# Second attention: values three slots behind the scores, and an output stage that runs tile by tile over four pairs of PSUM banks

**Trace summary.** One profiled execution on the slowest core, in us unless ns is written; L12 is line 12 of the kernel. 1 busy time (PEld: TensorE's weight loads), 2 busy tenths in 40 slices (PEclk: granted clock), 3 DMA queues, 4 the chain that ended last, 5 costly groups with the idle time before them and its releaser, 6 DMA issues.

```text
span 2604.3 us, 29710 instructions; the slowest of 8 cores (2519.4 to 2604.3 us)
## 1 busy us (share of the span) xinstructions
PE 1663.2 (64%) x9067; PEld 718.2 (28%) x9067; DVE 1330.7 (51%) x1889; ACT 1180.6 (45%) x1773; POOL 298.0 (11%) x312
## 2 busy tenths in 40 slices
PE   0674766566667845877755777777776445978830
PEld 0232212111212231455532321111112131545510
DVE  1543566656666772333328644545556872323334
ACT  0564688868888411111101287887883320111100
POOL 1001000000000005111212100000003405111113
PEclk9896888788888967988976977888898657988965
DMA  6051369920000004399994231111110005599977
GB/s 169 0 186 24 53 73 111 108 41 13 5 1 1 1 33 175 118 319 328 332 247 159 82 73 43 39 49 49 49 33 1 0 34 186 162 323 320 315 253 258
DMA packets 84777, 310.31 MB, mean 119 GB/s; under 512 B 10512, under 2 KB 13072, under 8 KB 71634
## 3 DMA queue, kind: packets, MB, share of 16 engines
q0 software_dynamic: 37008, 181.85, 28.1%
q1 hardware_dynamic: 45314, 118.18, 13.5%
q10 hardware_dynamic: 2304, 8.39, 1.0%
HBM read 257.82 MB, written 104.40 MB: 139 GB/s over the span
## 4 chain that ended last, share of the span: by engine, by line
PE 40%; DMA 16%; DVE 15%; issue 13%; ACT 10%; another core or an unknown queue 3%; SPq 1%; POOL 0%; DVEq 0%; ACTq 0%; POOLq 0%
DMA arA<-xs 10%; PE psB L755 7%; PE psA L790 4%; PE psA L876 4%; ACT arC L1232 3%; PE psB L1040 3%; PE psB L890 3%; DMA arD<-ys,posu 3%; PE psA L951 2%; PE psB L790 2%; PE psB L849 2%; DVE arD L1674 2%; PE psA L835 2%; PE psA L1019 2%
## 5 line engine op out<-in xcount | busy, mean ns | idle before, releaser
L1232 ACT ACTIVATE arC<-psA 128x1024 bf16<-128x1024 f32 (+1 forms) x320 | 276.8, 896 | 80.9 <-PE psA L1019 61.7
L1674 DVE TENSOR_TENSOR arD<-arC,arA 128x1024 bf16<-128x1024 bf16 (+1 forms) x320 | 192.6, 611 | 223.7 <-ACT arC L1232 187.6
L1187 ACT ACTIVATE arA<-psA,b1all 128x256 bf16<-128x256 f32 x184 | 77.2, 471 | 439.4 <-PE psA L876 434.0
L790 PE MATMUL psA<-arA 64*128 64x512 bf16 x684 | 180.6, 435 | 120.5 <-ACT arD L1158 120.5
L1040 PE MATMUL psB<-arD,arC 128*128 128x512 bf16 (+3 forms) x640 | 203.1, 404 | 59.1 <-DVE arD L1674 56.5
L1570 DVE COPY arA<-psB 128x1024 f32<-128x1024 f32 x92 | 112.7, 1225 | 224.1 <-PE psB L890 219.8
L1158 ACT ACTIVATE arD<-psA 128x1024 bf16<-128x1024 f32 x171 | 175.1, 1024 | 106.6 <-PE psA L790 80.4
L755 PE MATMUL psB<-xnT,arC 128*128 128x512 bf16 x768 | 194.1, 401 | 39.2 <-DMA arC<-w_inT_t 39.2
L1423 DVE TENSOR_REDUCE Sa<-xn_tok 128x1 f32<-128x1024 f32 x128 | 156.0, 1219 | 88.6 <-ACT xn_tok L1164 88.6
L1019 PE MATMUL psA<-arA,arC 64*128 64x512 bf16 (+3 forms) x640 | 130.3, 402 | 60.3 <-ACT arC L1232 57.9
L1423 DVE TENSOR_REDUCE Sa<-arC 128x1 f32<-128x1024 f32 x128 | 155.1, 1211 | 18.9 <-ACT arC L1164 18.9
(11 more groups left out here) (302 smaller groups left out, 2807.3 us busy)
## 6 DMA issues: line engine op xcount, KB each, us to landing
ys<-arA SPq DMA_DIRECT2D x92, 512.0 KB
arA<-xs SPq DMA_DIRECT2D x46, 512.0 KB
w_b<-W_t POOLq DMA_DIRECT2D x2, 8192.0 KB, 126.8
xs<-arC SPq DMA_DIRECT2D x1, 11776.0 KB, 39.2
stream<-x ACTq DMA_DIRECT2D x16, 512.0 KB, 15.8
arA<-tbl SPq DMA_DIRECT2D x8, 1024.0 KB, 5.6
out<-stream SPq DMA_DIRECT2D x16, 512.0 KB, 3.9
arC<-w_inT_t POOLq DMA_DIRECT2D x24, 256.0 KB, 7.8
```

The costliest lines, as they stand in the source:

```text
L790: mm = e.matmul(abank(2 * v + h)[:, ts(mc, 512)], qkb[hs, p % 2, 0, ts(qt)], qkb[hs, p % 2, 1, ts(2 * half + mc, 512)], start=True, stop=True)
L1232: e.activation(ering[:, r % 3, :, a:512], sbank(n)[:, :, a:512], AF.Exp, bias=-CSTAB, scale=0.125).then_inc(sm["b_exp"], 1)
L1674: e.tensor_tensor(pring[:, r % 4, :, a:512], ering[:, r % 3, :, a:512], ebv(g, x0, 512 - a), Alu.mult).then_inc(sm["b_mul"], 1)
```

**Timings so far.**

- time, median of 3 runs: 2601.12 us (2598.16 to 2637.97)
- the profiled execution's own time: 2606.99 us
- its span (slowest core, core 2): 2604.3 us
- mean granted clock, cores 0 to 3 and 4 to 7: 0.821 and 0.833
- second attention, first to last values matmul: 1503.8 to 1951.2 us
- output stage, last values to last add to the stream: 1951.4 to 2083.6 us
- busy in the whole span: PE 64%, DVE 51%, ACT 45%, POOL 11%
- one ScalarE pass over 128x1024 of PSUM in the output stage: 1.02 us, and 0.20 us to read its sum
- 32 matmuls of 512 columns of the output stage, at 1963.98 us: 7.07 us
- the same line's weight loads one after another, from 1955.71 us: every 0.43 us

**Reference program.**

```python
x = x + attn_a(layernorm(x))
x = x + ffn(layernorm(x))          # 8 experts, top 2, and a shared one
x = x + attn_b(layernorm(x))       # the change acts here
x = x + ffn(layernorm(x))

def attn_b(x):                     # 16 query heads of 64, ONE key/value head
    xn = layernorm(x, ln_g, ln_b)
    q = heads(xn @ Wq) * 64 ** -0.5
    k, v = split(xn @ Wkv)         # a null key and value are put in front
    sim = q @ k.T + position_bias  # causal
    out = softmax(sim) @ v
    return layernorm(out @ Wo, out_ln_g, out_ln_b)
```

**Change tried.** The values run three slots behind the scores. The output stage goes one row tile at a time through four pairs of banks. The first tiles no longer wait for the last group. The two passes of the layer norm's end that are left on VectorE cover 1024 columns each: (y - mean) * gain, then that times the reciprocal deviation plus the stream. The shift (out_ln_b) is added to the stream beforehand, inside the attention, one tile in each of groups 8 to 23. GpSimd has no arithmetic left here.

```diff
+    def ybank(lt):
+        return (psA, psB)[lt % 4 // 2][:, ts(lt % 2, 1024)]
 # tensor
-        for n in range(SLOT0[NGEN] + 2):
+        for n in range(SLOT0[NGEN] + 3):
             if n < SLOT0[NGEN]:
                 g, t, r = SLOTS[n]
                 scores(g, n, t)
-            if n >= 2:
-                g, t, r = SLOTS[n - 2]
-                values(g, n - 2, t, r)
+            if n >= 3:
+                g, t, r = SLOTS[n - 3]
+                values(g, n - 3, t, r)
...
-        e.wait_ge(sm["b_norm"], NGEN)
-        for sub in range(8):
-            pset = psA if sub % 2 == 0 else psB
+        for lt in range(NLT):
+            e.wait_ge(sm["b_norm"], (24, 24, NGEN - 1, NGEN)[min(lt, 3)])
+            if lt >= 4:
+                e.wait_ge(sm["b_onorm"], lt - 3)
             for i in range(8):
-                for b in range(4):
-                    if i == 0 and sub >= 2 and b % 2 == 0:
-                        e.wait_ge(sm["b_res"], ((sub - 2) * 2 + b // 2) * 2 + 2)
-                    mm = e.matmul(pset[:, ts(b, 512)],
-                                  optT[:, i, ts(sub * 2 + b // 2)],
-                                  wores[:, i, ts(b % 2, 512)],
+                for dc in range(2):
+                    mm = e.matmul(ybank(lt)[:, ts(dc, 512)],
+                                  optT[:, i, ts(lt)],
+                                  wores[:, i, ts(dc, 512)],
                                   start=(i == 0), stop=(i == 7))
             mm.then_inc(sm["b_oproj"], 1)
 # scalar: the two sums of tile lt, then the reciprocal deviation of tile lt - 1
+            e.activation(biased[:, 0:1024], ybank(lt), AF.Identity,
+                         scale=1.0 / 1024.0, accum_out=onrm[:, lt, 0:1]
                          ).then_inc(sm["b_sumsq"], 1)
...
+            e.activation(biased[:, 1024:2048], ybank(lt), AF.Square,
+                         accum_out=onrm[:, lt, 1:2]
+                         ).then_inc(sm["b_sumsq"], 1)
+            if lt > 0:
+                rstd(lt - 1)
 # vector, inside the attention, at t == 3 of a group
+                    if 8 <= g < 8 + NLT:
+                        o = stream[:, g - 8, :]
+                        e.tensor_tensor(o, o, outb_b, Alu.add
+                                        ).then_inc(sm["b_rb"], 1)
                     output(g - 1)
 # vector, output stage
+            e.scalar_tensor_tensor(yw, ybank(lt), onrm[:, lt, 0:1], outg_b,
+                                   op0=Alu.subtract, op1=Alu.mult
+                                   ).then_inc(sm["b_onorm"], 1)
+            if lt + 1 < NLT:
+                variance(lt + 1)      # two passes over 128x1
...
+            e.scalar_tensor_tensor(stream[:, lt, :], yw, onrm[:, lt, 2:3],
+                                   stream[:, lt, :], op0=Alu.mult,
+                                   op1=Alu.add).then_inc(sm["b_res"], 1)
 # gpsimd
-        for lt in range(NLT):
-            e.tensor_tensor(yw[:, 512:1024], ..., outg_b[:, 512:1024], Alu.mult)
-            e.tensor_tensor(yw[:, 512:1024], ..., outb_b[:, 512:1024], Alu.add)
```

More of the change, by code:

```diff
@@ L102, in build_nc @@
         "b_kev", "b_lnd", "b_mul", "b_norm", "b_nullz", "b_onorm", "b_oproj",
-        "b_proj", "b_qev", "b_qk", "b_rb", "b_rec", "b_res", "b_rg",
-        "b_rlb", "b_rlg", "b_rstd", "b_sumsq", "b_var", "b_vev", "b_vlog",
+        "b_proj", "b_qev", "b_qk", "b_rb", "b_rec", "b_res",
+        "b_rstd", "b_sumsq", "b_var", "b_vev", "b_vlog",
         "b_vmm", "b_vones", "b_vrev", "b_wscaled", "c_ones", "c_rs",
@@ L173, in build_nc @@
     lnmv = sbuf("lnmv", [128, 16, 2], F32)
+    onrm = lnb.ap().rearrange("p a b -> p (a b)").rearrange(
+        "p (a b) -> p a b", b=4)
     Sa = sbuf("Sa", [128, 2, 64], F32)
@@ L507, in sync_ffn @@
     def sync_ffn(e, f):
-        e.wait_ge(sm["a_res" if f == 0 else "b_res"], 32)
+        e.wait_ge(sm["a_res" if f == 0 else "b_res"], 32 if f == 0 else 16)
         e.wait_ge(sm["d_ffn_cast"], 64)
@@ L643, in gpsimd_attn_b @@
                     ).then_inc(sm["d_outln"], 16)
-        e.wait_ge(sm["d_outln"], 32)
-        for lt in range(NLT):
[L647 to L655, removed]
     def tensor_prog(e):
@@ L1237, in scalar_attn_b, with rstd @@
         reciprocals(NGEN - 1)
+        def rstd(lt):
+            e.wait_ge(sm["b_var"], 2 * lt + 2)
+            e.activation(onrm[:, lt, 3:4], onrm[:, lt, 2:3], AF.Ln,
+                         bias=epsb[:], scale=1.0).then_inc(sm["b_vlog"], 1)
+            e.wait_ge(sm["b_vlog"], lt + 1)
+            e.activation(onrm[:, lt, 2:3], onrm[:, lt, 3:4], AF.Exp,
+                         scale=-0.5).then_inc(sm["b_rstd"], 1)
         for lt in range(NLT):
-            sub, j = lt // 2, lt % 2
-            pset = psA if sub % 2 == 0 else psB
-            e.wait_ge(sm["b_oproj"], sub + 1)
+            e.wait_ge(sm["b_oproj"], lt + 1)
             if lt > 0:
[L1244 to L1249, removed]
-                         ).then_inc(sm["b_sumsq"], 1)
[L1251 to L1256, removed]
+                e.wait_ge(sm["b_sumsq"], 2 * lt - 1)
+            e.activation(biased[:, 0:1024], ybank(lt), AF.Identity,
+                         scale=1.0 / 1024.0, accum_out=onrm[:, lt, 0:1]
+                         ).then_inc(sm["b_sumsq"], 1)
+            if lt > 0:
+                e.wait_ge(sm["b_sumsq"], 2 * lt)
+            e.activation(biased[:, 1024:2048], ybank(lt), AF.Square,
+                         accum_out=onrm[:, lt, 1:2]
+                         ).then_inc(sm["b_sumsq"], 1)
+            if lt > 0:
+                rstd(lt - 1)
+        rstd(NLT - 1)
     def vector_prog(e):
@@ L1678, in vector_attn_b @@
                 if g >= 1 and t == 3:
+                    if 8 <= g < 8 + NLT:
+                        o = stream[:, g - 8, :]
+                        e.wait_ge(sm["d_outln"], 32)
+                        e.tensor_tensor(o, o, outb_b, Alu.add
+                                        ).then_inc(sm["b_rb"], 1)
                     output(g - 1)
@@ L1681, in vector_attn_b @@
         e.wait_ge(sm["d_outln"], 32)
-        for lt in range(NLT):
[L1683 to L1693, removed]
-            e.wait_ge(sm["b_rstd"], lt + 1)
[L1695 to L1710, removed]
@@ new lines, in variance @@
+        def variance(lt):
+            o = onrm[:, lt, :]
+            e.wait_ge(sm["b_sumsq"], 2 * lt + 2)
+            e.tensor_tensor(o[:, 3:4], o[:, 0:1], o[:, 0:1], Alu.mult
+                            ).then_inc(sm["b_var"], 1)
+            e.wait_ge(sm["b_var"], 2 * lt + 1)
+            e.scalar_tensor_tensor(o[:, 2:3], o[:, 1:2], 1.0 / 1024.0,
+                                   o[:, 3:4], op0=Alu.mult, op1=Alu.subtract
+                                   ).then_inc(sm["b_var"], 1)
+        for lt in range(NLT):
+            if lt == 0:
+                variance(0)
+            yw = ywk[lt % 3]
+            if lt >= 3:
+                e.wait_ge(sm["b_res"], lt - 2)
+            e.scalar_tensor_tensor(yw, ybank(lt), onrm[:, lt, 0:1], outg_b,
[3 more added lines that the diff above has]
+                variance(lt + 1)
+            e.wait_ge(sm["b_onorm"], lt + 1)
+            e.wait_ge(sm["b_rstd"], lt + 1)
@@ L1711, in vector_attn_b @@
             e.wait_ge(sm["b_rb"], lt + 1)
-            e.tensor_tensor(stream[:, lt, 512:1024], stream[:, lt, 512:1024],
-                            yw[:, 512:1024], Alu.add).then_inc(sm["b_res"], 1)
+            e.scalar_tensor_tensor(stream[:, lt, :], yw, onrm[:, lt, 2:3],
+                                   stream[:, lt, :], op0=Alu.mult,
+                                   op1=Alu.add).then_inc(sm["b_res"], 1)
     with nc.Block() as block:
```

**Predicted.** The output stage, bound by VectorE with a round trip through ScalarE, would become TensorE-bound; 2601 - 65 (output stage) - 10 (attention, net) = 2526 us, taken as 2530 us with a little loss of clock, range 2500 to 2562.

**Effect.** Change in run time: -3.2%.

| | before | after |
|---|---|---|
| time, median of 4 runs of each | 2611.86 us | 2528.14 us |
| lowest and highest | 2598.16, 2637.97 us | 2516.15, 2560.97 us |
| ratio, 95% interval | | 0.9681 (0.9591 to 0.9771) |
| the profiled execution, and its span | 2606.99, 2604.3 us | 2527.89, 2525.4 us (core 5) |
| attention, median of 8 cores | 447.4 us | 433.4 us |

The account below looks back on a forecast made before the run.

Parts of the forecast that it names:

- a gain of 65 us in the output stage: Output stage: 67 us instead of 132, from 61 us for the tiles and 6 us for the last.
- 10 us in the attention: Attention: net gain, 20 us from the third slot less some 10 us for the moved additions.
- the 2601 us from which it was reckoned: Whole kernel: the time before the change from which the forecast subtracted 65 and 10 us.
- TensorE becomes the limit, 3.8 us a tile: Output stage: TensorE's 16 matmuls outlast VectorE's 3.1 us and ScalarE's 2.9 us; 3.8 us a tile, 61 us.
- 7 us for the earlier start: Output stage: some 7 us of the 65 us gain comes from starting earlier.
- The strongest way to the other side: Output stage: low clock throughout, 6.9 us a tile, gain about 16 us, time about 2585 us; within 2%: chance 0.18.
- 20 us for the third slot: Attention: the third slot takes the multiply out of TensorE's way, gaining 20 us; little where the clock is low.
- 10 us for the 16 additions: Attention, groups 8 to 23: moved additions of about 1.3 us each delay the multiplies, costing some 10 us.

**Why the prediction was right, and where two of its terms were not.**

The prediction said 2530 us, a gain of 65 us in the output stage and 10 us in the attention. The time was 2528.1 us. The stages gave 70.4 us and 14.0 us.

That the time came within 2 us of the forecast is in part luck: 84.4 us off the 2601 us from which it was reckoned are 2517 us. Between the slowest cores of the two profiles the stages gained 85.8 us and what lies ahead of them 7.1 us, but what comes after the last add, where only a wait's count was changed, took 535.4 us in place of 521.4, 14.0 us longer.

**The main cause** is the output stage, from 131.7 to 61.3 us, 70.4 of the 84.4 us. Before, VectorE's chain held each of the 16 row tiles for 7.30 us. After, TensorE's 16 matmuls hold it for 3.46 us, and they run without a pause. Three steps between the two kernels were measured:

| kernel | output stage | step |
|---|---|---|
| before | 131.7 us | |
| before, GpSimd's two passes left out | 107.7 us | -24.0: two of VectorE's passes 0.69 us each in place of 1.46 us |
| new VectorE passes, old order | 80.0 us | -27.7: two passes of 1024 columns in place of six of 512, the first of them without the reciprocal deviation |
| the change | 61.3 us | -18.7: tile by tile, bank free after the first pass, ScalarE a tile ahead, earlier start |

Taken the other way round, with the old arithmetic in the new order, the stage took 110.7 us: the order alone is worth 21.0 us, and the arithmetic then 49.4 us. Either way the arithmetic is about 50 us and the order about 20 us.

Two things go with these 50 us. Before, VectorE's first pass of a tile needed the reciprocal deviation, and VectorE stood idle 0.86 us ahead of it, while ScalarE made it; the new first pass needs the mean alone, and follows the tiny passes at once (1966.09 and 1966.20 us in the old order with the new arithmetic). At 0.86 us a tile that wait would be some 14 of the 27.7 us, an estimate: no run parts it from the smaller number of passes. And the shift (out_ln_b, the bias of the layer norm) did not vanish but moved into the attention, where it costs 21.8 us (below), so the new arithmetic is worth 27.6 us on the whole.

**The step "TensorE becomes the limit, 3.8 us a tile"** was right in kind and a little too dear. 3.8 us allowed for some low clock; there was none. Before, each pause of TensorE of some 5 us was followed by some matmuls at half the clock, 0.43 us each: 30 matmuls took 8.15 to 9.36 us on core 2. After, the granted clock of the stage was 0.98 (2.4 GHz is 1), and 32 matmuls took 6.91 us throughout, 0.216 us each. That is 0.34 us a tile, the 5 us by which the forecast of the stage fell short. Inside the 65 us it counted 7 us for the earlier start; TensorE began 4.0 us sooner. The Trainium skill, TensorE: Matmul & The Clock Gate, section "Wait — 56ns, not 53.3ns?", gives 426.7 and 215.7 ns from start to start at 512 columns for the two clock levels; the two traces agree, with 0.43 and 0.216 us.

**The strongest way to the other side**, a low clock all through the stage because TensorE no longer rests, did not come: continuous work kept the high clock.

**The step "20 us for the third slot"** was mis-sized: it is worth 35.8 us without the moved additions (447.4 to 411.6 us) and 32.1 us with them (465.5 to 433.4 us). **The step "10 us for the 16 additions"** was mis-sized by about the same factor the other way: they cost 21.8 us with three slots and 18.1 us with two. The net was forecast at 10 us and came to 14.0 us, so two errors of nearly a factor of two cancelled, by luck. The four kernels together:

| attention | no additions | 16 additions |
|---|---|---|
| two slots behind | 447.4 us | 465.5 us |
| three slots behind | 411.6 us | 433.4 us |

Why the third slot is worth so much is read from the waits of the four kernels, core 5, in the attention (who waited for whom: us in total, times, longest). ACT arC are the exponentials, PE psA the scores, DVE arD the multiply, PE psB the values. Before:

```profile
PE psB L1040 <- DVE arD L1674: 59.3, 107, 6.1
ACT arC L1232 <- PE psA L1019: 59.3, 113, 4.3
...
ACT arC L1232 <- DVE arD L1674: 18.0, 31, 1.0
```

After, with both parts:

```profile
ACT arC L1225 <- PE psA L1012: 34.2, 63, 3.2
ACT arC L1225 <- DVE arD L1672: 30.0, 45, 2.0
PE psB L1033 <- DVE arD L1672: 24.9, 18, 5.3
```

Three slots without the additions:

```profile
ACT arC L1237 <- PE psA L1024: 26.4, 46, 3.3
ACT arC L1237 <- DVE arD L1684: 19.8, 44, 0.7
PE psB L1045 <- DVE arD L1684: 8.7, 6, 5.4
```

Two slots with the additions:

```profile
PE psB L1033 <- DVE arD L1672: 74.1, 107, 6.0
ACT arC L1225 <- PE psA L1012: 73.2, 114, 4.3
...
ACT arC L1225 <- DVE arD L1672: 21.8, 33, 2.1
```

ScalarE is the engine that sets the attention: busy 355 to 360 us in all four. Its two waits add to 77.3, 64.2, 46.2 and 95.0 us, in the order of the fences, and the attention on this core took 445.0, 432.0, 412.9 and 465.9 us: the lengths differ as the waits do, to within about 4 us. Without the additions, the third slot took TensorE's wait for the multiply from 59.3 to 8.7 us, nearly all of it, and so ScalarE's wait for scores from 59.3 to 26.4 us.

The prediction took it that at the low clock, where a slot costs TensorE about 1.6 us, the lag could gain little, and cut its worth for that. The reason holds, but for few slots. The 320 exponentials of core 5, cut into 16 blocks of 20, say so: three blocks of before (numbers 20 to 59 and 80 to 99) had a granted clock of 0.66 to 0.74, and together took 95.6 us with two slots and 94.0 us with three. The other 13, at 0.82 and more, went from 350.8 to 320.4 us. With the additions in both, the two blocks under 0.75 gained 0.8 us of 34 us. So the cut was too large because too much of the stage was counted as low.

Why the additions cost all their time is seen at one of them, in the changed kernel (timeline, core 5):

```profile
1654.11 1.22 DVE L1681 TENSOR_TENSOR stream<-stream,arC 128x1024 f32<-128x1024 f32 x1
...
1655.24 1.37 DVE L1654 TENSOR_TENSOR xnT<-psB,arD 64x512 bf16<-64x512 f32 x2
...
1656.65 1.90 DVE L1672 TENSOR_TENSOR arD<-arC,arA 128x1024 bf16<-128x1024 bf16 x3
1657.43 1.02 ACT L1225 ACTIVATE arC<-psA 128x1024 bf16<-128x1024 f32 x1 [1.36 <-DVE arD L1672]
```

The addition stands right ahead of the scaling of a finished group. Together they keep VectorE from the multiplies for 2.5 us; ScalarE fills the three buffers that hold its exponentials (ering) and then waits 1.36 us. 16 x 1.22 us are 19.5 us, and the attention became 21.8 us longer, though VectorE was busy only 247 of its 433 us. Another place for them, or a deeper ring, was not tried, so that the neighbouring pass and the ring's depth are what makes them dear is read from this one place and not shown by a run.

**What to carry to other kernels.**

An engine that is busy only half of a stage need not have free time where its neighbours have two or three buffers between them: passes put in there can cost their whole length, here 21.8 us for 19.5 us of work. A producer that waits for a consumer's consumer in program order (here scores behind values behind multiply) can be freed by one more slot of lag, if the buffers allow it. Read its worth from the wait that the slot can remove (here 59.3 us of waiting, worth 32 to 36 us), and before discounting it for a low clock count how many slots run at one. Splitting an elementwise pass between VectorE and GpSimd can save nothing: GpSimd's two passes a tile made VectorE's stage 24.0 us longer, and as two more VectorE passes of 0.69 us a tile they would be about 22 us, an estimate that no run tested. So compare the duration of the same pass with and without the neighbour before counting the halves.

**What the runs showed of the hardware.**

VectorE and GpSimd passes with two SBUF inputs took turns, by the durations whole pass by whole pass: a VectorE pass took 1.46 us beside GpSimd, 0.69 us alone. The Trainium skill, SBUF — State Buffer, section "Who interferes with whom", says that such a VectorE instruction contends with a GpSimd instruction that reads SBUF, and that whoever issues first blocks the other for the whole instruction; the traces agree, as the pass at 1969.50 us was not slowed and the next one, at 1970.29 us, was. It holds for tiny passes too. With the old arithmetic in the new order, a VectorE pass over one column that took 0.16 us in the changed kernel took 1.14 us behind GpSimd's:

```profile
1975.42 1.15 POOL L654 TENSOR_TENSOR arD<-arD,arC 128x512 f32<-128x512 f32 x1 [3.53 <-DVE arD L1713]
1975.43 5.30 PE L1067 MATMUL psB<-arB,xnT 128*128 128x512 bf16 x16 [2.70 <-DVE arD L1713]
1975.45 1.14 DVE L1699 SCALAR_TENSOR_TENSOR lnb<-lnb 128x1 f32<-128x1 f32 x1
...
1981.74 3.61 PE L1067 MATMUL psB<-arB,xnT 128*128 128x512 bf16 x16 [1.02 <-DVE arD L1713]
```

The same kernel shows the clock. After the pause of 2.70 us above TensorE's 16 matmuls took 5.30 us, part of them at the low level; after the one of 1.02 us they took 3.61 us, all at the high one. But a pause of the same length was not always followed by the low level:

```profile
1937.16 3.61 PE L1067 MATMUL psA<-arB,xnT 128*128 128x512 bf16 x16 [2.71 <-DVE arD L1713]
```

On this core six pauses were of 2.7 us: after four of them the next 16 matmuls took 4.95 to 5.30 us, after two 3.61 us. After its shorter pauses, 0.49 to 1.37 us, it was 3.61 us each time.
